# A two-layer transformer tower: another order of the statistics, the masks and SiLU in the first phase

### Which function is being tuned?

```python
h = einsum('bsf,fd->bsd', x, W) + pe                  # 8 x 1024 x 128
xn = layernorm(h)
q, k, v = (xn @ W_Q, xn @ W_K, xn @ W_V)              # 8 heads of 16
scores = einsum('bhtd,bhsd->bhts', q, k) / sqrt(16)
ret = einsum('bhts,bhsd->bhtd', scores * decay, v)    # decay: causal, gamma_head ** (t - s)
h = h + silu(xn @ W_G + group_norm(ret)) @ W_O
raw = layernorm(h) @ w_gating                         # 6 experts, the largest one is taken
...
```

### What does the change do?

On DVE, the scaling of the state for tile 0 (`carried(n, 0)`) is put ahead of the second norm's statistics; the clamp (`tc`) and the mask of tile 2 (`masked(n, 2)`) are put ahead of the statistics of group n+2. On ScalarE, `inverse(n + 2)` is put behind the three SiLU instructions in the steps from 0 on. No instruction is added or removed.

```diff
--- before.py
+++ after.py
@@ -739,9 +739,9 @@
                                ).then_inc(S["g"], 1)
                 act.wait_ge(S["k_ps"], n + 2)
                 copy(kk[(n + 1) % 2][:, :], ps_m[1][:, :], "k")
-            if nx2 and n != -1:
-                inverse(n + 2)
             if nx2 and n < 0:
+                if n != -1:
+                    inverse(n + 2)
                 normal(n + 2)
             if p1:
                 act.wait_ge(S["tc"], n)
@@ -890,10 +891,11 @@
                 dve.tensor_tensor(vare[:, :].rearrange("p (c t) -> p c t", c=GT),
                                   ps_m[1][:, :].rearrange("p (c t) -> p c t", c=GT),
                                   eps_scale[:, :].unsqueeze(1).to_broadcast([P, GT, P]), ALU.add).then_inc(S["vare"], 1)
+            if cur:
+                carried(n, 0)
             if p2:
                 stats("r2", stat2, mv2, "h1", "st2", n - 2, 4 * (n - 2))
             if cur:
-                carried(n, 0)
                 masked(n, 1)
             if nx2:
                 dve.wait_ge(S["h0_ps"], n + 3)
@@ -912,13 +914,13 @@
                                          ).then_inc(S["nm2"], 1)
             if cur:
                 carried(n, 1)
-            if nx2:
-                stats("r1", stat1, mv1, "h0", "st1", n + 2, 2 * (n + 2))
             if p1:
                 dve.wait_ge(S["t2"], n)
                 dve.tensor_scalar(tc[:, :], t2[:, :], SILU_MIN, None, ALU.max).then_inc(S["tc"], 1)
             if cur:
                 masked(n, 2)
+            if nx2:
+                stats("r1", stat1, mv1, "h0", "st1", n + 2, 2 * (n + 2))
             if p2:
                 route(n - 2)
             if nx2:
```

### What did one profiled run look like?

One profiled execution on the slowest core, in us unless ns is written; L12 is line 12 of the kernel. 1 busy time (PEld: TensorE's weight loads), 2 busy tenths in 40 slices (PEclk: granted clock), 3 DMA queues, 4 the chain that ended last, 5 costly groups with the idle time before them and its releaser, 6 DMA issues.

```text
span 763.8 us, 15193 instructions
## 1 busy us (share of the span) xinstructions
PE 680.6 (89%) x5080; PEld 504.3 (66%) x5080; DVE 517.6 (68%) x1487; ACT 410.9 (54%) x852; POOL 273.8 (36%) x309
## 2 busy tenths in 40 slices
PE   3789999999999998629999999599999999999983
PEld 1556666666666666429999998366766677666742
DVE  3267787777777777465557556458797887977742
ACT  3567777877877775514445543235454454544422
POOL 2011333334343342424656555333360523603010
PEclk9999999999999999659999999899999999999996
DMA  8200000001000000044432221310101020000000
GB/s 227 91 5 5 18 19 19 19 19 24 20 21 19 19 16 15 22 106 118 132 104 80 74 70 39 93 29 1 55 2 56 1 55 29 1 27 1 27 29 28
DMA packets 51028, 33.16 MB, mean 43 GB/s; under 512 B 14468, under 2 KB 47480, under 8 KB 50712
## 3 DMA queue, kind: packets, MB, share of 16 engines
q1 hardware_dynamic: 45372, 22.35, 10.9%
q0 software_dynamic: 4416, 9.09, 3.4%
q10 hardware_dynamic: 1164, 0.76, 0.4%
HBM read 18.90 MB, written 14.72 MB: 44 GB/s over the span
## 4 chain that ended last, share of the span: by engine, by line
PE 79%; DVE 9%; issue 4%; DMA 3%; POOL 2%; ACT 2%; SPq 0%; DVEq 0%; POOLq 0%; ACTq 0%
PE p_ps_a L1532 14%; PE ps_y L1137 8%; PE p_ps_r L493 5%; PE p_ps_s L482 4%; PE p_ps_s L1519 4%; PE p_ps_s L1521 4%; PE p_ps_s L1520 4%; DVE p_prob L806 3%; PE p_ps_r L498 3%; PE ps_h L1127 2%; PE p_ps_m L537 2%; PE ps_h L1128 2%; PE ps_h L1129 2%; PE p_ps_f L1589 2%; PE p_ps_f L1543 2%
## 5 line engine op out<-in xcount | busy, mean ns | idle before, releaser
L1643 ACT ACTIVATE p_prob<-p_ps_s,p_top_n 128x1024 f32<-128x1024 f32 x64 | 71.4, 1115 | 136.8 <-DVE p_top_n L1703 136.8
L1532 PE MATMUL p_ps_a<-p_prob,p_xs 128*128 128x512 f32 x256 | 124.5, 610 | 7.8 <-DVE p_xs L1711 7.8
L1703 DVE TENSOR_REDUCE p_top_n<-p_ps_s 128x1 f32<-128x1024 f32 x64 | 77.9, 1217 | 24.5 <-PE p_ps_s L1521 23.8
L1100 POOL DMA_INDIRECT yt_dram<-y_sb,to x74 | 72.0, 973 | 62.0 <-DVE y_sb L1248 44.9
L806 DVE TENSOR_TENSOR p_prob<-p_ps_s,p_causal 128x1024 f32<-128x1024 f32 x64 | 78.0, 1219 | 12.3 <-PE p_ps_s L482 12.2
L376 POOL DMA_INDIRECT xs_dram<-p_send,p_row_i x64 | 62.5, 977 | 39.8 <-ACT p_send L773 18.9
L1532 PEld LDWEIGHTS p_ps_a<-p_prob,p_xs 128*128 128x128 f32 x256 | 46.1, 193 | 45.6 <-issue 43.6
L1137 PE MATMUL ps_y<-w,hid 128*128 x592 | 72.1, 275 | 0.5 <-DVE y_sb L1248 0.5
L1519 PE MATMUL p_ps_s<-p_x_hi,p_k_hi 128*128 128x512 f32 x128 | 68.2, 532 | 1.7 <-ACT p_prob L1643 1.2
L1137 PEld LDWEIGHTS ps_y<-w,hid 128*128 128x128 f32 x592 | 69.2, 192 | 0.7 <-issue 0.7
L385 POOL TENSOR_TENSOR p_x_lo<-p_xnT,p_x_hi 128x512 fp32r<-128x512 f32 x16 | 20.4, 1278 | 135.1 <-ACT p_xnT L662 135.1
(11 more groups left out here) (258 smaller groups left out, 1617.3 us busy)
## 6 DMA issues: line engine op xcount, KB each, us to landing
xe<-xs_dram SPq DMA_DIRECT2D x37, 129.0 KB, 2.2
out<-p_o_sb SPq DMA_DIRECT2D x16, 256.0 KB, 2.3
p_back<-yt_dram SPq DMA_DIRECT2D x7, 512.0 KB, 4.2
w<-in_L_ffn_w SPq DMA_DIRECT2D x12, 256.0 KB, 5.0
yt_dram<-y_sb,to POOLq DMA_INDIRECT x74
xs_dram<-p_send,p_row_i POOLq DMA_INDIRECT x64, 2.3
we<-in_L_ffn_We SPq DMA_DIRECT2D x4, 256.0 KB
be<-in_L_ffn_be SPq DMA_DIRECT2D x1, 1024.0 KB
```

The source lines that it names most:

```text
L1100: pool.indirect_dma_start(out=m.yt_dram, in_=y_sb[(j - 1) % NY][:, s, :], in_offset=None, out_offset=bass.IndirectOffsetOnAxis(ap=to[(j - ...
L1532: mm = pe.matmul(half(ps_a, hf), xs[i][:, :], half(prob[i], hf), start=(kt == 0), stop=(kt == TPB - 1))
L1643: act.activation(prob[(8 * u + kt) % NP][:, :], ps_s[kt % 2][:, :], ACT.Exp, bias=top_n[:, kt:kt + 1], accum_out=sum_s[:, kt:kt + 1]).then ...
L1703: dve.tensor_reduce(top_n[:, kt:kt + 1], ps_s[kt % 2][:, :], AXX, ALU.max, negate=True).then_inc(S["top"], 1)
```

### What were the times without the change?

| what | us |
|---|---|
| median of 3 runs | 767.04 (766.49 to 767.41) |
| the profiled execution | 765.65 |
| its span in the profile | 763.8 |
| busy, TensorE matmuls | 680.6 (89%) |
| busy, DVE | 517.6 (68%) |
| busy, ScalarE | 410.9 (54%) |
| busy, GpSimd | 273.8 (36%) |

### Did it help?

The edit cost 0.92% of the run time.

| | us |
|---|---|
| before, median of 4 | 767.09 (766.49 to 767.41) |
| after, median of 4 | 773.55 (772.78 to 775.25) |
| ratio | 1.0092 (95% interval 1.008 to 1.0103) |
| span of the profiled execution, before and after | 763.8 and 771.8 |

Slower, as forecast, by 6.5 us where 12 were forecast. All of it arises ahead of phase 2: its first transposes start at 338.9 us before and 346.7 us after, and from there to the end it is 424.9 and 425.1 us. The two profiled executions are 8.0 us apart, which is more than the medians: 6.9 us of it had arisen when the last output projection of phase 1 started (317.4 and 324.3 us), and 1.0 us lies between that and phase 2 (21.4 and 22.4 us). No run explains that last 1.0 us; with the first move alone the stretch took 21.5 us. The granted clock is 0.964 of full speed in both.

What follows compares the result with a forecast made beforehand. TensorE and DVE, each in strict order, were taken to hold each other up; 0.8 + 0.2, about 1.0 us for each of twelve steps, gave +12 us: 779.0 us, slower, between 771.5 and 784.0 (slower 0.88).

Steps and rivals of the forecast that it cites:

- first move: On DVE, state scaling ahead of the second norm's statistics: second mask about 0.9 us later, next tokens' embedding 0.8 us later.
- What bounds: Loop of sixteen steps of about 18 us: TensorE and DVE hold each other up; the wait ending last counts.
- The size of that term: Embedding's matmuls, at 158.42 us before, wait for the second mask's end, about 159.2: 0.8 us later in steps 2 to 13.
- earlier transposes: On TensorE, transposes waiting for the scaled state begin only some 0.2 us earlier and meet the same wait.
- second move: On DVE, clamp and third mask ahead of the next statistics: none of the 0.8 us comes back, about 0.2 us lost.
- The 0.2 us of cost: On DVE, the clamp now waits for GpSimd's sum, costing about 0.2 us in each of steps 2 to 13.
- SiLU ahead of the root: On ScalarE: only hidden time, no size given.
- The way to the other side: TensorE's slack absorbs the embedding's delay and earlier masks return most of 8.5 us: about 761 us; chance of faster 0.06.

### Why the direction was right and the size too large

**What bounds.** It was said that TensorE and DVE hold each other up in a loop of in-order steps, and that only the wait that ends last counts. Right: DVE's busy time is the same within 2.3 us (517.6 and 519.9), TensorE's within 4 (680.6 and 684.5), no instruction was added, and the kernel still lost 6.5 us, all ahead of phase 2.

**The first move.** It was said that scaling the state ahead of the second norm's statistics leaves DVE idle for the carry (the product that brings the state forward), pushes the second mask about 0.9 us back behind 1.4 us of statistics, and so holds the embedding, whose bank that mask empties, by 0.8 us. The mechanism is right, and it is the main cause: with this move alone the kernel took 771.99 us against 765.89, +6.1 us, and TensorE's wait at the embedding for the mask rose from 0.5 to 12.5 us in total. With the mask put right behind the early scaling and the statistics behind both, that wait fell to 1.8 us, and the mean step from 18.48 to 18.09 us, though that kernel as a whole still took 771.05 us, for two reasons told below.

**The size of that term is the step that failed.** The sum was 0.8 + 0.2 = 1.0 us a step; measured were 18.50 - 17.94 = 0.56 us, the mean of steps 2 to 13. The 0.8 us was taken from one step and multiplied by twelve. That step was an odd one. Odd steps have a product with the carried state between the values of tile 0 and its carry, and even steps (which begin an image) have not. In odd steps the time from the start of tile 1's scores to the embedding was 0.97 + 1.25 = 2.22 us before and 0.64 + 2.34 = 2.98 after, +0.76, close to the 0.8 forecast. In even steps TensorE reached its transposes earlier, already had to wait there for the scaled state behind the statistics, and started them 1.42 us after those scores instead of 0.97: the time was 2.68 us before and 2.98 after, only +0.30. The mean, 0.53 us, gives 6.4 us over twelve steps (medians of each kind of step). An even step before the change, from its timeline:

```profile
173.44 0.71 PE L482 MATMUL p_ps_s<-p_q,p_kk 32*128 32x256 f32 x8
174.20 0.38 DVE L799 BATCH_NORM_AGGREGATE p_mv<-p_stat 128x2 f32<-128x6 f32 x4 [0.17 <-DVE p_stat L792]
...
174.50 0.26 DVE L816 TENSOR_TENSOR p_state<-p_ps_j,p_state_scale 128x128 f32<-128x128 f32 x1
...
174.67 1.21 DVE L806 TENSOR_TENSOR p_prob<-p_ps_s,p_causal 128x1024 f32<-128x1024 f32 x1
...
174.86 0.63 PE L548 MATMUL p_ps_j<-ident,h 128*128 128x128 f32 x4 [0.70 <-issue]
```

The scores ended at 174.15, and the mask started only at 174.67: it was half a microsecond late already, so the new order could delay it less, and the 0.70 us that TensorE stood idle ahead of its transposes were there to be won back. The prediction allowed 0.2 us for earlier transposes; they came 0.33 us earlier in odd steps and 0.78 in even ones.

**The second move.** It was said that clamp and third mask ahead of the next tokens' statistics give nothing back and cost 0.2 us. Nearly right: with clamp, third mask and SiLU moved alone the kernel took 765.81 us against 765.89 (ratio 0.9996, 0.9987 to 1.0006). The 0.2 us of cost, for which no row was named, weren't there: the mean step went from 17.94 to 17.96 us, and in the changed kernel DVE stood idle at most 0.07 us ahead of a clamp. The values' wait for masks went from 8.5 to 0.9 us in total, 0.61 us a step, and came back as later waits for the routing (0.28) and for the third scaling of the state (0.39).

**SiLU ahead of the root.** It was called hidden time on ScalarE. Together with the second move it costs nothing, but "hidden" undersells it: it is what makes the second move harmless. With the root ahead of SiLU again and everything else as changed, the kernel took 800.19 us against 773.55, since the root waits up to 4.4 us for statistics that now end late, and SiLU stood behind it.

**The way to the other side** that was named, about 761 us, was that TensorE's slack would swallow the embedding's delay while earlier masks give back up to 8.5 us. Neither happened: that wait is real, but only changed its place. What can be had is in the first move, by an order that was not foreseen; that its time, 762.10 us, is near 761 is chance. With the state and the second mask both ahead of the statistics, in the steps that embed, and ScalarE's copy of the turned tokens ahead of the roots, the kernel took 762.10 us against 766.34. Before those runs I had expected the order of state and mask alone to bring that; alone, in all steps, it took 771.05 us, because the late statistics held the copy (0.44 us a step), and in the last steps of the loop nothing hid them (from the last embedding to the last output projection 51.5 us became 55.5).

Four steps of the changed kernel, 3, 4, 5 and 7, took 18.6 to 18.9 us, its other ones nearly all 18.4. Most of this comes with the second move: with clamp, third mask and SiLU moved alone, steps 3, 5 and 7 took 17.9 us where the later odd ones took 17.6, while with the first move alone steps 3, 5 and 7 took 18.44 us like the other odd ones. In steps 3 and 5 the extra 0.3 us lies between the values of tile 2 and the scores of tile 3, where TensorE waits for the routing, and in step 7 at the matmuls that wait for the third scaling. Step 4 was the longest even one in the kernel before too (18.42 us against 18.15). What sets these steps apart stays open.

### What carries over to other kernels?

When an instruction that must wait is moved ahead of one that is ready, the in-order engine loses the wait as filler, and what stands behind both can pay; look first at which buffer the third instruction empties. Before multiplying a delay by the number of steps, measure the same stretch in each kind of step (here even and odd, first and last), for a step with slack pays less. A wait that vanishes from the list is no gain until the next start on the bounding engine has moved: here the values' matmuls waited nearly 8 us less for masks, and with those moves alone the time stayed.

### What did the runs show of the hardware?

With the root put back ahead of SiLU, TensorE's granted clock fell for stretches in the middle of the loop: it was 1.00 in a 3 us stretch in which TensorE was busy 1.75 us, then 0.66 and 0.72, then 1.00 again after stretches with hardly a pause. The eight matmuls of the output projection took 2.03 us there, at a granted clock of 0.51, which is the 1.2 GHz level, and 1.12 us in the same step of the changed kernel. As a mean over the span the clock was 0.944 against 0.964. The longest pause of TensorE in the step ahead of the fall was 1.25 us. The same pause stands in steps whose clock stayed at 1.00 (one from 189.74 to 209.47 us, 19.73 us long), so the pause alone does not decide it, and no run shows what does.

The price can be read from the steps. Of the twelve, six at 1.00 took 19.83 us as a mean and six at 0.89 to 0.92 took 21.39, against 18.50 in the changed kernel, which had 1.00 in all twelve. So the stall itself cost 1.33 us a step, about 18.6 us over 14 steps, and the clock 1.56 us in each of six steps, 9.4 us. Together that is 28.0 of the 30.5 us by which the two profiled spans differ (802.3 and 771.8), and step 1, at 0.87, holds most of the rest. So the kernel lost 26.6 us against the changed one by its times (800.19 - 773.55) where 18 us were expected. The profiled execution is the longest of its four (804.10 us at 0.944); the shortest took 796.91 us at 0.954. The Trainium skill, TensorE: Matmul & The Clock Gate, section "Part 1: The HAM clock gate (the "warmup" mystery)", says that the chip gates this clock by how busy the engine has been, between just two levels, 1.2 and 2.4 GHz. The trace agrees with its two levels: the granted clock is 1.00 in most stretches and 0.51 in the 2.03 us of that projection, the 0.66 over 3 us lies between as a mean of both, and the projection's 2.03 us is 1.8 times 1.12.
